# Graph network message stage: gather and scatter once per block of 128 edges instead of once per step

## The diff under test

Gather and scatter of the message stage run once for each of the 831 (832) blocks. Gathered rows lie in a ring of 16 blocks; all steps of a block read the same row set. The backward sums of a block lie in a ring of 8: VectorE adds each step's sums from PSUM to the ring entry, times zero when the step begins a block. The work that finds the repeated sources moves to `relation_maxima`, once per block. VectorE and GpSimd wait on counts that they read from a table into registers. GpSimd's loop is written out instead of looped.

```diff
@@ edge_messages, GpSimd @@
-            def scatter(j, b, u):
-                if u == 0:
-                    pool.wait_ge(s_row, j + 1)
-                pool.wait_ge(s_bs, j * U + u + 1)
-                if u >= 2:
-                    pool.wait_ge(s_sum[u - 2], (j + 1) * 16)
-                elif past(j, 1):
-                    pool.wait_ge(s_sum[u + 2], j * 16)
+            def scatter(k):
+                nonlocal ends
+                if k % 32 == 0:
+                    ends = registers(nc, pool, mybir.EngineType.Pool, K.reg_l, k, 32, STEPS, 1)
+                if k >= 2:
+                    pool.wait_ge(s_sum[(k - 2) % 4], ((k - 2) // 4 + 1) * 16)
+                    pool.sem_inc(s_sent, 1)
+                pool.wait_ge(s_bs, ends[k % 32] & 1023)
                 settle(pool, K)
-                pool.indirect_dma_start(T.sums[u % 2], ... sidx[:, b, u:u + 1] ..., bsum[:, b, u, :], None, compute_op=ALU.add)
+                pool.indirect_dma_start(T.sums[k % 2], ... K.sidx[:, k:k + 1] ..., bsum[:, (k + 1) % SB, :], None, compute_op=ALU.add)
+            def landed(k):
+                pool.wait_ge(s_ga[k % 4], (k // 4 + 1) * 16)
+                pool.sem_inc(s_got, 1)
+            pool.sem_inc(s_sent, SB)
+            for k in range(NB + RB):
+                if RB <= k < BLOCKS + RB:
+                    scatter(k - RB)
+                if LEAD <= k < NB + LEAD:
+                    landed(k - LEAD)
+                if k < NB:
+                    pool.indirect_dma_start(ga[:, (k + 1) % RB, :], None, T.ab, ... K.bsrc[:, k:k + 1] ...)
@@ edge_messages, VectorE @@
-            def compare(j, b, u):
-                ...
-                dve.scalar_tensor_tensor(same[:, b % 2, u, :], src_ps[:, u, :], K.srcv[:, ds(j * U + u, 1)], K.upto[:, :],
-                                         ALU.is_equal, ALU.mult, accum_out=dup[:, b, u:u + 1]).then_inc(s_same, 1)
+            def compare(j, b):
+                ...
+                dve.tensor_tensor(same[:, b % 2, :, :], src_ps[:, :, :],
+                                  K.srcv[:, ds(j * U, U)].unsqueeze(2).to_broadcast([P, U, P]), ALU.is_equal).then_inc(s_same, 1)
+            def backward(n, u, step):
+                if not (isinstance(n, int) and n == 0):
+                    dve.wait_ge(s_bs, n)
+                dve.wait_ge(s_sent, step & 1023)
+                settle(dve, K)
+                row = bsum[:, ds(step & (SB - 1), 1), :].rearrange("p a c -> p (a c)")
+                dve.scalar_tensor_tensor(row, row, K.cont[:, ds(n, 1)], bwd_ps[u % 2][:, :], ALU.mult, ALU.add).then_inc(s_bs, 1)
                 for u in range(U):
                     n = j * U + u
-                    if not first or u >= ADD_LAG:
-                        add(n - ADD_LAG, (u - ADD_LAG) % U, w[u])
-                    if u == 0:
-                        dve.wait_ge(s_ga[b], filled(j, b, RG, 16 * U))
+                    dve.wait_ge(s_got, step[u + ADD_LAG] & 1023)
                     dve.wait_ge(s_pre, n + 1)
                     ...
-                    if not final:
-                        compare(j + 1, (b + 1) % RG, u)
+                    if u == U - 1 and not final:
+                        compare(j + 1, (b + 1) % RG)
+                    if not first or u >= ADD_LAG:
+                        add(n - ADD_LAG, (u - ADD_LAG) % U, step[u])
+                        backward(n - ADD_LAG, (u - ADD_LAG) % U, step[u])
@@ edge_messages, ScalarE @@
-                act.activation(bsum[:, b, u, :], bwd_ps[u % 2][:, :], ACT.Copy).then_inc(s_bs, 1)
@@ relation_maxima, VectorE, for each group of 8 blocks @@
+            def firsts(j, b):
+                for q in range(2):
+                    dve.wait_ge(s_src, j * 2 + q + 1)
+                    for u in range(G // 2):
+                        v = q * G // 2 + u
+                        last = dve.scalar_tensor_tensor(junk[:, v, :], src_ps[q][:, u, :], srcf[:, ds(j * G + v, 1)], K.upto[:, :],
+                                                        ALU.is_equal, ALU.mult, accum_out=dup[:, v:v + 1])
+                ...
+                dve.tensor_scalar(K.sidx[:, ds(j * G, G)], rowf[:, :], K.trash[:, 0:1], None, ALU.add).then_inc(s_dup, 1)
@@ relation_maxima, TensorE, for each group of 8 blocks @@
+            def sources(j, b):
+                ...
+                        pe.matmul(src_ps[q][:, u, :], hl[:, b % 2, v, 0:1].to_broadcast([P, P]), K.identb128[:, :],
+                                  start=True, stop=False)
+                        last = pe.matmul(src_ps[q][:, u, :], hl[:, b % 2, v, 1:2].to_broadcast([P, P]), K.identb[:, :],
+                                         start=False, stop=True)
```

More of the change, by code:

```diff
@@ L38 @@
 KKC = -(-KSTEPS // P)
+KB = -(-NB // P)
+RB, SB = 16, 8
+STEP_TOP = (WINDOWS - 1) * 1024 + BLOCKS + 1
 EPAD = BLOCKS * P + 2 * P
@@ L192, in ps, with loads @@
         return t[:, 0:n].rearrange(f"p ({names}) -> p {names}", **dims)
+    def loads(self, K, n):
+        K.loaded += 16 * n
+        return K.weights, K.loaded
     def sem(self, name):
@@ L321, in lists @@
         key16 = ph.sb("key16", [P, KKC, P], BF16)
+        inner = ph.sb("inner", [P, WINDOWS], I32)
+        split = ph.sb("split", [P, WINDOWS])
+        extra = ph.sb("extra", [P, KB, WINDOWS])
+        more = ph.sb("more", [P, KB])
+        ends = ph.sb("ends", [P, KB], I32)
+        step_b = ph.sb("step_b", [P, KC])
+        step_wb = ph.sb("step_wb", [P, KC], I32)
         plan, kplan = Plan(ph, "w", WINDOWS, KC), Plan(ph, "k", KWINDOWS, KKC)
@@ L334, in lists @@
             moves.append((2, [index[:, v * P:(v + 1) * P] for v in range(u, u + 4)], by_group(K.index)[:, u:u + 4, :], NG))
+        for u in range(0, G, 4):
+            moves.append((1, [rows[:, v, 0, :] for v in range(u, u + 4)], by_group(K.bsrc)[:, u:u + 4, :], NG))
         for u in range(0, G, 4):
@@ L458, in _ @@
             plan.pairs(dve, L, K, off64[:, :], K.grid[:, :])
+            L.link(dve.tensor_scalar(step_b[:, :], plan.bk[:, :], float(BLOCKS), 1.0, ALU.min, ALU.add))
+            L.mark(dve.scalar_tensor_tensor(step_wb[:, :], plan.w[:, :], 1024.0, step_b[:, :], ALU.mult, ALU.add))
+            L.link(dve.tensor_scalar(inner[:, :], off64[:, 0:WINDOWS], P - 1, None, ALU.bitwise_and))
+            L.link(dve.scalar_tensor_tensor(split[:, :], inner[:, :], 0.0, plan.some[:, :], ALU.is_gt, ALU.mult))
+            L.link(dve.tensor_tensor(extra[:, :, :], plan.first[:, :].unsqueeze(1).to_broadcast([P, KB, WINDOWS]),
+                                     K.bgrid[:, :].unsqueeze(2).to_broadcast([P, KB, WINDOWS]), ALU.is_le))
+            L.link(dve.tensor_tensor(extra[:, :, :], extra[:, :, :], split[:, :].unsqueeze(1).to_broadcast([P, KB, WINDOWS]), ALU.mult))
+            L.link(dve.tensor_reduce(more[:, :], extra[:, :, :], AX.X, ALU.add))
+            L.link(dve.scalar_tensor_tensor(ends[:, :], more[:, :], 1.0, K.bgrid[:, :], ALU.add, ALU.add))
             dve.sem_inc(s_made, 1)
@@ L646, in relation_maxima @@
         runT = ph.sb("runT", [P, RG, G, RH])
+        srcf = ph.sb("srcf", [P, NB])
+        halves = ph.sb("halves", [P, NB, 2], BF16)
+        real = ph.sb("real", [P, 1])
+        hl = ph.sb("hl", [P, 2, G, 2], BF16)
+        junk = ph.sb("junk", [P, G, P], BF16)
+        dup = ph.sb("dup", [P, G])
+        rowf = ph.sb("rowf", [P, G])
+        src_ps = [ph.ps(f"src_ps{q}", [P, G // 2, P]) for q in range(2)]
         mT_ps = [ph.ps(f"mT_ps{b}", [RH, G * P]) for b in range(2)]
@@ L652, in relation_maxima @@
         s_beg = [ph.sem(f"beg{b}") for b in range(2)]
-        s_idx, s_m, s_tr, s_scan, s_bk, s_rt = (ph.sem(n) for n in ("idx", "m", "tr", "scan", "bk", "rt"))
+        s_idx, s_m, s_tr, s_scan, s_bk, s_rt, s_hl, s_src, s_dup = (
+            ph.sem(n) for n in ("idx", "m", "tr", "scan", "bk", "rt", "hl", "src", "dup"))
         block = ph.block()
@@ L754, in back @@
                 last.then_inc(s_bk, 1)
-            pipeline(pe, GROUPS, RG, [(2, back), (1, transpose)])
+            def sources(j, b):
+                pe.wait_ge(s_hl, j + 1)
+                for q in range(2):
+                    if past(j, 1):
+                        pe.wait_ge(s_dup, j * 5 - 4 + q)
+                    settle(pe, K)
+                    for u in range(G // 2):
+                        v = q * G // 2 + u
+                        pe.matmul(src_ps[q][:, u, :], hl[:, b % 2, v, 0:1].to_broadcast([P, P]), K.identb128[:, :],
+                                  start=True, stop=False)
+                        last = pe.matmul(src_ps[q][:, u, :], hl[:, b % 2, v, 1:2].to_broadcast([P, P]), K.identb[:, :],
+                                         start=False, stop=True)
+                    last.then_inc(s_src, 1)
+            pipeline(pe, GROUPS, RG, [(2, back), (1, transpose), (1, sources)])
 def node_maxima(nc, K, T):
@@ L775, in to_keys, with _ @@
             return out, term[q * KWIN:(q + 1) * KWIN, :, r, :, :].rearrange("p t s h -> p t (s h)")
+        @block.sync
+        def _(sp):
```

(94 more changed lines are left out.)

170 lines of the change are left out of this document (94 added, 76 removed).

## What the kernel has to compute

```python
src_full = concat([src, dst]); dst_full = concat([dst, src])   # every edge is used both ways
ef_full  = concat([ef, ef])
edge_in  = concat([nf[src_full], nf[dst_full], ef_full], axis=-1)
msg = leaky_relu(edge_in @ We1) @ We2          # hidden width 256
red = segment_sum(msg, dst_full, num_segments=N)
out = leaky_relu(concat([nf, red]) @ Wn1) @ Wn2
```

## The kernel as it stood

| | before |
|---|---|
| median of 3 runs | 5967.66 us (5963.02 to 5967.94) |
| profiled execution | 5964.97 us, span 5963.1 us |
| PE, DVE, ACT, POOL busy, share of span | 60%, 58%, 31%, 68% |
| granted TensorE clock, mean | 0.740 of full speed |
| span from the first gather of the message stage to its last scatter, about | 2750 to 5715 us |
| gathers (L1450), scatters (L1441) of the message stage | 928, 928 |
| gathers of relation_maxima (L688) | 832 |

### One profiled run, no edit

One profiled execution on the slowest core, in us unless ns is written; L12 is line 12 of the kernel. 1 busy time (PEld: TensorE's weight loads), 2 busy tenths in 40 slices (PEclk: granted clock), 3 DMA queues, 4 the chain that ended last, 5 costly groups with the idle time before them and its releaser, 6 DMA issues. The chain is left out here.

```text
span 5963.1 us, 102898 instructions
## 1 busy us (share of the span) xinstructions
PE 3565.2 (60%) x16911; PEld 2517.5 (42%) x16912; DVE 3440.8 (58%) x10967; ACT 1824.5 (31%) x4228; POOL 4051.4 (68%) x3995
## 2 busy tenths in 40 slices
PE   0242222221477777155777777777777777777767
PEld 0121111111466666142454455445444454455546
DVE  4642222221666666895766666666666666666654
ACT  0120000000355555334333333333333333333332
POOL 3147777776577777520788888888888888888870
PEclk9875555555555555568889888888889888888889
DMA  2255555553355555224888888888888888888874
GB/s 54 79 152 143 145 145 145 145 145 89 91 128 127 128 128 129 108 48 130 188 173 174 176 175 174 175 175 173 174 174 175 174 172 175 176 174 174 175 146 136
DMA packets 917013, 874.26 MB, mean 147 GB/s; under 512 B 231004, under 2 KB 767996, under 8 KB 916760
## 3 DMA queue, kind: packets, MB, share of 16 engines
q0 software_dynamic: 238848, 434.00, 35.9%
q1 hardware_dynamic: 641111, 406.09, 25.7%
q10 hardware_dynamic: 37008, 33.70, 2.4%
HBM read 623.00 MB, written 250.35 MB: 146 GB/s over the span
## 5 line engine op out<-in xcount | busy, mean ns | idle before, releaser
L1441 POOL DMA_INDIRECT sums<-msg_bsum,msg_sidx x928 | 1477.3, 1592 | 296.8 <-issue 262.7
L1601 PEld LDWEIGHTS msg_both_ps<-msg_onehot,msg_hid 128*128 128x128 f32 x3712 | 621.0, 223 | 1373.8 <-issue 1124.3
L1450 POOL DMA_INDIRECT msg_ga<-ab,msg_idx x928 | 920.9, 992 | 401.5 <-issue 237.7
L1614 PE MATMUL msg_pre_ps<-msg_rw,msg_lt 128*128 128x512 f32 x1856 | 1116.1, 687 | 11.4 <-DMA msg_rw<-ab 8.7
L688 POOL DMA_INDIRECT max_xe<-rows,max_idx x832 | 800.2, 962 | 422.8 <-issue 253.2
L1601 PE MATMUL msg_both_ps<-msg_onehot,msg_hid 128*128 128x64 f32 x3712 | 640.7, 302 | 689.5 <-ACT msg_bsum L1558 687.3
L1527 DVE TENSOR_TENSOR msg_hid<-msg_xs,msg_low_ps 128x512 f32<-128x512 f32 x928 | 638.2, 688 | 711.3 <-ACT msg_low_ps L1552 707.2
L864 POOL TENSOR_SCALAR att_keyhot<-k_ramp,att_keys 128x128 f32<-128x128 f32 x1028 | 616.7, 617 | 279.4 <-ACT att_keys L936 279.4
L1603 PE MATMUL msg_both_ps<-msg_hid,msg_same 128*128 128x256 f32 x1856 | 708.7, 468 | 0.0
L976 PE MATMUL att_sum_ps<-att_px,att_keyhot 128*128 128x136 f32 x2056 | 559.1, 453 | 230.4 <-DVE att_px L898 225.2
L1552 ACT ACTIVATE msg_low_ps<-msg_xs 128x512 f32<-128x512 f32 x928 | 557.2, 600 | 256.3 <-DVE msg_xs L1520 255.5
(11 more groups left out here) (266 smaller groups left out, 5350.5 us busy)
## 6 DMA issues: line engine op xcount, KB each, us to landing
msg_rw<-ab SPq DMA_DIRECT2D x928, 128.0 KB
att_xe<-xe SPq DMA_DIRECT2D x1028, 72.0 KB, 2.5
xe<-max_xe SPq DMA_DIRECT2D x104, 576.0 KB, 3.5
att_keyrow<-key ACTq DMA_DIRECT2D x257, 128.0 KB, 3.4
msg_lt<-in_efT SPq DMA_DIRECT2D x928, 32.0 KB
msg_ga<-ab,msg_idx POOLq DMA_INDIRECT x928
sums<-msg_bsum,msg_sidx POOLq DMA_INDIRECT x928
rows<-node_rows SPq DMA_DIRECT2D x50, 288.0 KB, 2.4
```

What stands on the lines that cost most here:

```text
L1441: pool.indirect_dma_start(T.sums[u % 2], bass.IndirectOffsetOnAxis(ap=sidx[:, b, u:u + 1], axis=0), bsum[:, b, u, :], None, compute_op=ALU ...
L1450: pool.indirect_dma_start(ga[:, b, u, :], None, T.ab, bass.IndirectOffsetOnAxis(ap=idx[:, b, u:u + 1], axis=0)).then_inc(s_ga[b], 16)
L1601: pe.matmul(fwd_ps[u % 2][:, q * WIN:(q + 1) * WIN], hid[:, b % 2, u, HID + q * P:HID + (q + 1) * P], onehot[:, b, u, :], start=True, stop ...
L1614: pe.matmul(pre_ps[u % 2][:, :], lt[:, b, u, :], rw[:, b % 2, u, :], start=True, stop=True).then_inc(s_pre, 1)
```

## Measured

New time over old: 0.948, so faster.

| | before | after |
|---|---|---|
| median | 5967.52 us (5963.02 to 5968.55, 8 runs) | 5656.57 us (5653.47 to 5659.61, 8 runs) |
| ratio, 95% interval | | 0.948 (0.9469 to 0.949) |
| span of the profiled execution | 5963.1 us | 5649.6 us |
| first to last scatter of the message stage | 2856.3 to 5810.2 us, 2953.9 us | 2844.7 to 5498.8 us, 2654.1 us |
| scatters | 928, one in 3.187 us | 831, one in 3.198 us |

The kernel is 311 us faster. First the page of the kernel after, its head and sections 1 and 3: busy time of each engine with its share of the span and instructions; packets, MB and share of the DMA engines' time by queue.

A forecast was written before the change was run, and what follows sets the result against it. The prediction took GpSimd's gathers and scatters to bound the message stage. It summed 5968 - 309 + 40 + 10 + 5 to about 5714 us, predicting 5715 us with a range of 5650 to 5860 us.

The forecast's parts named there:

- the longer lists: Outside the message stage, at the start: the longer lists were to cost about 10 us.
- The pairs removed at an unchanged price: Message stage, GpSimd: 831 instead of 928 gather and scatter pairs at 3.19 us each, 309 us less.
- GpSimd's new register and semaphore work: Message stage, GpSimd: 0.03 to 0.06 us a block, some 40 us back.
- The steps would pass in under 2.9 us: Message stage: the 928 steps must pass in about 2.9 us each, the other engines having slack.
- VectorE's own busy time: Message stage: VectorE was to stay near 2.1 us busy a step.
- the backward add: Message stage, VectorE: new add in each step, priced like the 128x256 add at 0.42 us.
- the tighter engine: Message stage: PE (TensorE), busy 2.44 us a step at a clock of 0.87, was called tighter than VectorE.
- the 5 us set aside for stalls of TensorE: Message stage: stalls of PE (TensorE) when the clock dips may cost a little; 5 us in the sum.
- The way to the other side: Message stage: VectorE's chain takes 3.35 us a step and sets the stage, kernel near 6130 us; chance of slower 0.11.
- The comparisons in relation_maxima are free: relation_maxima: eight added VectorE comparisons, some 4 us, stay under a gather group's 10 us; stage time kept within 10 us.

## Looking back

### Why the prediction was right, and where it was off

The main cause of the measured outcome: GpSimd sets the pace of the message stage by its own time for each scatter and gather, 3.19 us a pair, and the change takes 97 of 928 pairs away. 97 x 3.187 = 309 us, of a measured difference of 311. That the two numbers are so close is in part luck: in the two traces, 313.5 us apart, the stretch between the first and the last scatter gained 300 us, the longer lists cost 7, and 21 came from stages that the forecast did not count on. With 97 pairs that do nothing useful put back beside all the rest of the change, the kernel took 5995.6 us and the gain was gone (with 29 us more, mostly waits for the landing of the added transfers). With compute instructions in their place, which move no byte, it grew by 151 us, about as much as they held GpSimd up (97 x 1.50 = 146). With half of the gathered and scattered bytes, DMA share down from 0.83 to 0.57, it kept its time within 12 us, and the message stage got 15 us shorter. The Trainium skill, page "Perfetto Trace Analysis", section "DMA Instruction — SWDGE (GPSIMD)", says that the recorded end of such an instruction is when the last DSP has written its descriptors, not when the data has moved. This case's trace agrees: half the bytes left the scatter at 1590 ns and the gather at 995.

The forecast was 5714 us, with a range of 5650 to 5860, and 5656.6 us were measured, just inside its low end. Point by point:

- The pairs removed at an unchanged price, 309 us less: right, scatter and gather kept 1.59 and 0.99 us.
- GpSimd's new register and semaphore work, forecast at 0.03 to 0.06 us a block and 40 us in all: this is the term that was mis-sized, since hardly any such cost is to be seen. A block's scatter follows the last in 3.198 us instead of 3.187, 9 us in all, and these lie in single long gaps (57 over 0.35 us instead of 36), not in every block. The usual 0.305 us between two instructions did not grow, and none of the 25 table reads of 2.2 us after the first scatter, one every 32 blocks, falls into a long gap: the sequencer makes them while the engine works. What the long gaps wait for is not settled; with half of the bytes 7 of them were left.
- The steps would pass in under 2.9 us: right, but the room was smaller than it was made to look. VectorE's own busy time was forecast at 2.1 us a step and measured 2.21 (771.0 us over the 349 steps from 4000 to 5000 us), the backward add being priced at 0.42 us and taking 0.477, yet without scatters the steps still took 2.66 us. Busy time left out the 4.5 us in which VectorE stands still for a register read every 16 steps (the kernel before stood still for 3.9 us at each of its own reads). Nor is TensorE the tighter engine, as the forecast had it: without scatters TensorE waits 140 of 1000 us for VectorE, and VectorE 28 us for TensorE. Of the 5 us set aside for stalls of TensorE nothing can be told apart: with the term above they come to 9 us at most. From 4500 to 5500 us the mean granted clock rose from 0.87 to 0.93, and TensorE's busy share from 0.77 to 0.79.
- The way to the other side, steps of 3.35 us that set the stage: this did not happen. With no scatters at all the new steps ran at 2.66 us and the old ones at 2.75, both under the 2.86 us a step that 831 pairs take, so the rebuilt step was no danger here, and by this pace not the source of the gain; no run had 831 pairs beside the old steps.
- The comparisons in relation_maxima are free: right, its gathers kept 944 ns and their gaps of 0.30 us. The longer lists at the start cost 7 us, where 10 were forecast.
- Not forecast: 21 us outside the message stage. 15 of them are one gather of relation_maxima that took 16.0 us before and does not after. It ends 1.1 us after VectorE's 22.7 us memset; when that was held back, the gather grew to 28.3 us, ending again 1.1 us after it, and the kernel by 11 us. Why it waits at all stays open. The other 6 us are spread over the attention and output stages and were not traced to a cause.
- The first gather of the message stage comes 3.2 us after the last store of its table instead of 17.8, because its indices no longer wait for ScalarE. It gained nothing: from that store to the first scatter both kernels take 39.8 us, as TensorE's first step waits for its weights to land (16 us in the kernel before).

### What to carry to other kernels

Where an engine issues indirect DMAs back to back, with the same short gap in front of each and no other engine named as the releaser, count its instructions: here the gain was the number taken away times their full pitch, and neither the bytes nor the busy share of the DMA engines, 0.82, told it. Before such a stage is cut further, run it once with the limiting instructions left out, since the next limit may be near; here it is 2.66 us a step against 2.86, and with no scatter left at all the kernel took 5457.4 us, only 199 us less. Price new register work by the engine whose sequencer does it, and by whether that engine has work under way meanwhile. And when an experiment puts work back, look at what its own semaphores add: with the 97 pairs came 25 waits for their landing, 30.8 us in all.

### What the runs showed of the hardware

- Register reads from a table in SBUF: VectorE's sequencer took 4.64 us for 19 values (0.24 us each), GpSimd's 2.21 us for 32 (0.07 us each), SyncE's 0.30 us for 4 (0.07 us each). In the kernel before VectorE took 3.86 us for 16 (0.24 us each). With half of the bytes (DMA share 0.57 instead of 0.83) VectorE's 19 took 4.33 us instead of 4.66, from 4000 to 5000 us. The Trainium skill, page "Runtime: NRT & Kernel Launch", section "Instruction fetch mechanics", gives about 200 ns a register for loads, there for those that the runtime adds; VectorE's reads are near that, GpSimd's and SyncE's are about a third of it.
- A gather of 128 rows keeps GpSimd for 994 ns with rows of 2048 bytes and 995 with rows of 1024, a scatter with add 1591 ns with 1024 bytes and 1590 with 512. With no scatters between them the gathers of 2048 bytes took 945 ns, as much as those of 576 bytes in relation_maxima (944).
- A compute instruction on GpSimd can be recorded as beginning 0.56 us before the scatter ahead of it ends.
- One gather of GpSimd stayed open until 1.1 us after VectorE's memset had ended, in one kernel though it had begun 4.5 us before that memset did (28.3 us instead of 0.94).
